# Reordering the side work of a gated cross-attention kernel: scaling first, banks freed earlier, weights and mask rows moved

**Profile.** How to read it: one execution, slowest core, us unless ns; L and a number is a source line. 1 busy time by engine, 2 the same in 40 slices (tenths; PEclk the granted TensorE clock), 3 DMA queues, 4 the chain that set the end, 5 groups by cost and what they waited for, 6 DMA issues and landing times.

```text
span 674.1 us, 16818 instructions; the slowest of 8 cores (663.8 to 674.1 us)
## 1 busy us (share of the span) xinstructions
PE 631.2 (94%) x6754; PEld 473.2 (70%) x6754; DVE 447.7 (66%) x853; ACT 465.0 (69%) x621; POOL 517.8 (77%) x345
## 2 busy tenths in 40 slices
PE   5899999999999999989998997999999978889997
PEld 4456777767777777767776675787777777757886
DVE  5687666666665665654788755446666777789944
ACT  3697777778777665765876675657776977646633
POOL 6589889889888876886898897769997744758820
PEclk9999999999999999999999999899999999969999
DMA  8689999999999999999999999999999983334000
GB/s 249 190 165 217 216 238 182 225 210 246 227 223 214 206 239 180 169 249 227 232 209 245 206 233 193 233 194 251 239 223 198 225 195 117 74 75 174 2 1 4
DMA packets 370477, 128.04 MB, mean 190 GB/s; under 512 B 354432, under 2 KB 360928, under 8 KB 370016
## 3 DMA queue, kind: packets, MB, share of 16 engines
q1 hardware_dynamic: 358304, 105.20, 83.3%
q10 hardware_dynamic: 12096, 21.77, 12.6%
HBM read 36.43 MB, written 0.11 MB: 54 GB/s over the span
## 4 chain that ended last, share of the span: by engine, by line
PE 51%; DMA 13%; POOL 11%; DVE 9%; issue 8%; SPq 4%; ACT 3%; POOLq 0%; DVEq 0%; ACTq 0%
PE ps L774 17%; PE ps L635 7%; PE ps L637 7%; PE ps L636 6%; DMA W<-work 4%; DMA W<-third_probabilities 4%; DMA W<-W 3%; POOL third_probabilities L583 3%; POOL W L583 3%; PE ps L975 3%; POOL work L583 3%; SPq L426 3%; PE ps L1020 2%; DVE tile_score_maxima L1449 2%; PE ps L953 2%
## 5 line engine op out<-in xcount | busy, mean ns | idle before, releaser
L1449 DVE TENSOR_REDUCE tile_score_maxima<-ps 128x1 f32<-128x1500 f32 x112 | 192.4, 1718 | 144.3 <-PE ps L637 144.3
L774 PE MATMUL ps<-context_rows,W 128*128 128x128 bf16 (+1 forms) x2688 | 251.2, 220 | 11.3 <-DMA W<-work 5.4
L774 PEld LDWEIGHTS ps<-context_rows,W 128*128 128x128 bf16 (+1 forms) x2688 | 211.1, 96 | 19.6 <-issue 10.4
L774 PE MATMUL ps<-context_rows_low,W 128*128 128x128 bf16 x1344 | 165.4, 218 | 0.0
L1134 ACT ACTIVATE work<-ps,minus_maxima 128x1500 f32<-128x1500 f32 x75 | 113.2, 1509 | 67.3 <-DVE minus_maxima L1456 67.3
L583 POOL TENSOR_TENSOR work<-work 128x1500 bf16<-128x1500 f32 x38 | 116.2, 3057 | 31.0 <-ACT work L1144 26.0
L583 POOL TENSOR_TENSOR third_probabilities<-third_probabilities 128x1500 bf16<-128x1500 f32 x37 | 112.4, 3038 | 35.8 <-ACT third_probabilities L1144 32.4
L774 PEld LDWEIGHTS ps<-context_rows_low,W 128*128 128x128 bf16 x1344 | 130.2, 97 | 5.9 <-issue 1.4
L635 PE MATMUL ps<-context_T,queries_outputs 128*128 128x500 bf16 x336 | 128.7, 383 | 1.8 <-DVE rcol L1514 1.6
L583 POOL TENSOR_TENSOR W<-work,x_rows 128x1500 bf16<-128x1500 f32 x37 | 112.7, 3045 | 20.8 <-ACT x_rows L1144 15.1
L637 PE MATMUL ps<-context_T,queries_outputs 128*128 128x500 bf16 x336 | 128.5, 382 | 0.0
(11 more groups left out here) (279 smaller groups left out, 926.5 us busy)
## 6 DMA issues: line engine op xcount, KB each, us to landing
context_rows<-in_ctx_rows ACTq DMA_DIRECT2D x42, 256.0 KB, 4.0
context_T<-in_ctx_T ACTq DMA_DIRECT2D x42, 250.0 KB, 4.3
W<-in_W SPq DMA_DIRECT2D x3, 768.0 KB, 6.0
M_N_split<-in_V SPq DMA_DIRECT2D x1, 2048.0 KB, 8.1
context_rows<-in_ctx_rows SPq DMA_DIRECT2D x6, 256.0 KB, 7.9
context_T<-in_ctx_T SPq DMA_DIRECT2D x6, 250.0 KB, 7.3
queries_outputs<-M_N_split SPq DMA_DIRECT2D x32, 46.9 KB, 2.1
W<-in_W SPq DMA_DIRECT2D x5, 256.0 KB, 5.1
```

Source lines behind the costliest of these rows:

```text
L774: last = pe.matmul(outputs_of(tau), v[0:n, a, c, :], cx_part(b % 2, low, slice(C * c, C * (c + 1)))[0:n], start=a + c + low == 0, stop=a = ...
L1449: dve.tensor_reduce(m_raw[:, tau % 4:tau % 4 + 1], scores_of(tau), mybir.AxisListType.XY, ALU.max, negate=True).then_inc(sem("m_raw"), 1)
```

**Old kernel.**

- median of 3 runs: 678.55 us (677.26 to 704.35)
- profiled execution's own time: 675.84 us
- its span on the slowest core: 674.1 us (cores 663.8 to 674.1)
- TensorE busy: 631.2 us, 94%
- GpSimd, ScalarE, VectorE busy: 517.8, 465.0, 447.7 us
- mean granted TensorE clock per core: 0.987 to 0.992 of full
- attention loop: about 42 to 556 us
- first experts and keys: about 556 to 594 us
- second attention and experts: about 594 to 674 us

**Task.**

```python
x = x + tanh(g_xattn[0]) * _L0_xattn_ref(layernorm(x), ctx, ctx, Wq, bq, Wk, bk, Wv, bv, Wo, bo)   # 16 heads of 64
x = x + tanh(g_ffn[0])   * _L0_ffn_ref(layernorm(x), Wg, W1, b1, W2, b2)     # 8 experts, each takes its top k tokens of ALL
x = x + tanh(g_xattn[1]) * _L1_xattn_ref(layernorm(x), ctx, ctx, mask, w_q, w_k, w_v, w_o)         # 16 heads of 8, masked
x = x + tanh(g_ffn[1])   * _L1_ffn_ref(layernorm(x), Wr, W1, W2)             # 8 experts, 2 per token, silu
```

**Change tried.**

- In the loop VectorE does the low halves, the slot's work and the lone steps right behind the next tile's scaling, ahead of the next maximum, and not at the end of the step. ScalarE does the outputs' high half and the slot's work between the exponential and the probabilities' high half. GpSimd splits a piece of context ahead of the tile's low half.
- The bank of a projection is free once its first reader is done (`g_read`), that of a mean once it is subtracted (`g_centred`).
- Five loads of W1 (256 KB each) leave the loop and come behind its last transpose, ahead of W2.
- Eleven copies of mask rows (107x1500 bf16 each) leave VectorE and become DMAs on the SyncE queue; five stay on ScalarE. The key rows behind them wait for all sixteen.
- The second sigmoids are spread over four steps, and `shift(0)` no longer waits for all stacked queries.

```diff
--- before.py
+++ after.py
@@ -62,21 +62,21 @@
          22: ("project", 0), 28: ("project", 1), 29: ("mean", 0), 30: ("var", 0), 33: ("router", 0),
          42: ("project", 2), 49: ("project", 3), 50: ("mean", 1), 51: ("var", 1), 53: ("router", 1)}
 RELEASED_BY = {"query": ("q_lo", FIRST + 1), "fold": ("fold_lo", 1), "output bias": ("ob_r", 1), "output bias column": ("ob", 1),
-               "project": ("g_x1", 1), "mean": ("g_sq", 1), "var": ("g_sd", 1), "router": ("g_ez", 1)}
+               "project": ("g_read", 1), "mean": ("g_centred", 1), "var": ("g_sd", 1), "router": ("g_ez", 1)}
 
 
 VECTOR_AT = {62: (("inverse", 0, 0),), 63: (("inverse", 0, 1),), 64: (("inverse", 0, 2),), 65: (("inverse", 0, 3),),
              66: (("scale", 0, 0),), 68: (("sigmoid", 0, 0),), 69: (("sigmoid", 0, 1),), 70: (("sigmoid", 0, 2),),
              71: (("sigmoid", 0, 3),),
              104: (("inverse", 1, 0), ("inverse", 1, 1)), 105: (("inverse", 1, 2), ("inverse", 1, 3)), 106: (("scale", 1, 0),),
-             108: (("sigmoid", 1, 0), ("sigmoid", 1, 1)), 109: (("sigmoid", 1, 2), ("sigmoid", 1, 3))}
+             108: (("sigmoid", 1, 0),), 109: (("sigmoid", 1, 1),), 110: (("sigmoid", 1, 2),), 111: (("sigmoid", 1, 3),)}
 PIECES = 4
 MASK_AT, KEEP_AT, KEEP_ROWS_AT, LANES_AT, MOVE_AT = 0, 4, 12, 40, 76
 
 LOWS = 3
 CT_LOAD, CX_LOAD = (0, 1, 2), (4, 5, 6)
 CT_LOW, CX_LOW = (-1, 0, 1), (3, 4, 5)
-W1_EARLY = {52: 0, 59: 1, 66: 2, 73: 3, 80: 7}
+W1_FIRST = (0, 1, 2, 3, 7)
 LOW_T, LOW_X = NK // LOWS, KC * C // LOWS
 
 
@@ -92,9 +92,8 @@
 MERGE = (5, 6)
 OWN_MOVE = 0
 MASK_ROWS = ((16, 0, 16), (48, 16, 16), (80, 32, 16), (99, 48, 8))
-MASK_BY_VECTOR = {TILES - 3: ((0, 0), (0, 1)), TILES - 2: ((0, 2), (0, 3))}
 MASK_BY_SCALAR = {TILES - 3: ((0, 4), (0, 5), (0, 6), (0, 7), (1, 2))}
-MASK_LAST = tuple((1, j) for j in (0, 1, 3, 4, 5, 6, 7))
+MASK_BY_DMA = ((0, 1, 2, 3), (0, 1, 3, 4, 5, 6, 7))
 KEY_SEMS = 2
 MASKED = -float(2 ** 100)
 LANES = 16
@@ -426,12 +425,11 @@
                 sp.dma_start_transpose(turned[tau % RING][:, 0], prob_rows[tau % RING][0]).then_inc(sem(f"turned_hi{tau % RING}"), 16)
                 sp.wait_ge(sem("p_lo"), tau + 1)
                 sp.dma_start_transpose(turned[tau % RING][:, 1], prob_rows[tau % RING][1]).then_inc(sem(f"turned_lo{tau % RING}"), 16)
-                if tau in W1_EARLY:
-                    sp.wait_ge(sem("fold_lo"), 8)
-                    sp.wait_ge(sem("ob_mm"), 1)
-                    e = W1_EARLY[tau]
-                    sp.dma_start(W1[:, e], W1_d[:, e]).then_inc(sem("ld_W1"), 16)
-
+
+            sp.wait_ge(sem("fold_lo"), 8)
+            sp.wait_ge(sem("ob_mm"), 1)
+            for e in W1_FIRST:
+                sp.dma_start(W1[:, e], W1_d[:, e]).then_inc(sem("ld_W1"), 16)
             sp.wait_ge(sem("pv_mm"), TILES - 2)
             sp.dma_start(W2[:, 0:3], W2_d[:, 0:3]).then_inc(sem("ld_W2a"), 16)
             sp.wait_ge(sem("pv_mm"), TILES - 1)
@@ -440,8 +438,18 @@
             sp.dma_start(W1[:, 4:7], W1_d[:, 4:7]).then_inc(sem("ld_W1b"), 16)
             sp.dma_start(W2[:, 6:E], W2_d[:, 6:E]).then_inc(sem("ld_W2c"), 16)
 
+            sp.wait_ge(sem("g_proj"), OWN_PART)
+            sp.wait_ge(sem("shift_ones"), 1)
+            sp.wait_ge(sem("mbias"), 1)
             for b in range(OWN_B):
-                sp.wait_ge(sem(f"ks_mask{b}"), T1)
+                if b:
+                    sp.wait_ge(sem("rows_turned"), 1)
+                for j in MASK_BY_DMA[b]:
+                    sp.dma_start(ks[0:KS_ROWS, b, j], mask_rows[0:KS_ROWS, :]).then_inc(sem("masks_moved"), 16)
+
+            sp.wait_ge(sem("ks_mask"), STEPS1 - sum(map(len, MASK_BY_DMA)))
+            sp.wait_ge(sem("masks_moved"), 16 * sum(map(len, MASK_BY_DMA)))
+            for b in range(OWN_B):
                 sp.wait_ge(sem("kv_lo"), 3 * (b + 1))
                 for j in range(T1):
                     tau = T1 * b + j
@@ -573,6 +581,12 @@
                     pool.memset(v[:, NK:KC * P], 0.0).then_inc(sem("padded"), 1)
 
             for g in range(1 - LEAD, TILES):
+                piece = low_piece(g, CT_LOW)
+                if piece:
+                    context_T_low(*piece)
+                piece = low_piece(g, CX_LOW)
+                if piece:
+                    context_rows_low(*piece)
                 tau = g + LEAD - 1
                 if tau < TILES:
 
@@ -591,12 +605,6 @@
                     pool.wait_ge(sem("shift_ones"), 1)
                     link(pool.tensor_scalar(keep[:, 1:2], keep[:, 0:1], 0.0, None, ALU.is_ge))
                     pool.tensor_scalar(repk[:, :], rep[:, :], keep[:, 1:2], None, ALU.mult).then_inc(sem("repk"), 1)
-                piece = low_piece(g, CT_LOW)
-                if piece:
-                    context_T_low(*piece)
-                piece = low_piece(g, CX_LOW)
-                if piece:
-                    context_rows_low(*piece)
 
             pool.wait_ge(sem("p_lo"), TILES)
             pool.wait_ge(sem("pv_mm"), TILES)
@@ -891,7 +899,7 @@
             key_or_value(2)
             group(OWN_GROUP, "router")
             pe.wait_ge(sem("g_ez"), OWN_GROUP + 1)
-            pe.wait_ge(sem("ld_W1"), 16 * len(W1_EARLY))
+            pe.wait_ge(sem("ld_W1"), 16 * len(W1_FIRST))
 
             def up0(e):
                 if e >= 2:
@@ -1148,7 +1156,7 @@
                 b, j = part
                 act.wait_ge(sem("g_proj"), OWN_PART)
                 act.wait_ge(sem("shift_ones"), 1)
-                act.activation(ks[0:KS_ROWS, b, j], mask_rows[0:KS_ROWS, :], ACT.Copy).then_inc(sem(f"ks_mask{b}"), 1)
+                act.activation(ks[0:KS_ROWS, b, j], mask_rows[0:KS_ROWS, :], ACT.Copy).then_inc(sem("ks_mask"), 1)
 
             def outputs_high(p):
 
@@ -1180,6 +1188,11 @@
                 tau = g + LEAD - 1
                 if tau < TILES:
                     exponentials(tau)
+                if g >= 2 and g % 2 == 0:
+                    outputs_high(g // 2 - 1)
+                if g >= 1 and g % 2 and g // 2 in SLOTS:
+                    use_slot(g // 2)
+                if tau < TILES:
                     probabilities_high(tau)
                     piece = low_piece(tau, CT_LOAD)
                     if piece and piece[0] > 1:
@@ -1192,10 +1205,6 @@
                 for k in range(2 * g + 16, 2 * g + 18):
                     if BEFORE_SECOND_TILE <= k < H:
                         query_high(k)
-                if g >= 2 and g % 2 == 0:
-                    outputs_high(g // 2 - 1)
-                if g >= 1 and g % 2 and g // 2 in SLOTS:
-                    use_slot(g // 2)
                 for part in MASK_BY_SCALAR.get(g, ()):
                     copy_mask(part)
 
@@ -1268,8 +1277,8 @@
                 act.activation(o1[64 * (j % 2):64 * (j % 2) + VW, b, j // 2, :], bank(6, R1, VW), ACT.Copy
                                ).then_inc(sem("b_ev"), 1)
 
+            shift(0)
             act.wait_ge(sem("qs_lo"), T1 // 2)
-            shift(0)
             for tau in range(STEPS1):
                 j, b = tau % T1, tau // T1
                 if tau >= 2:
@@ -1413,14 +1422,16 @@
                 dve.wait_ge(sem("g_proj"), j + 1)
                 dve.wait_ge(sem("tanh"), 1)
                 dve.wait_ge(sem("ld_x"), 16)
-                link(dve.tensor_scalar(part_of(sq, j), part_bank(j), ob[:, :], gates[:, 0:1], ALU.add, ALU.mult))
+                dve.tensor_scalar(part_of(sq, j), part_bank(j), ob[:, :], gates[:, 0:1], ALU.add, ALU.mult).then_inc(sem("g_read"), 1)
+                dve.wait_ge(sem("g_read"), j + 1)
                 dve.tensor_tensor(part_of(xT, j), part_of(xT, j), part_of(sq, j), ALU.add).then_inc(sem("g_x1"), 1)
 
             def group(part, i, piece=0, pieces=PIECES):
 
                 if part == "centre":
                     dve.wait_ge(sem("g_mean"), i + 1)
-                    link(dve.tensor_tensor(group_of(xn, i), group_of(xT, i), group_bank(i), ALU.subtract))
+                    dve.tensor_tensor(group_of(xn, i), group_of(xT, i), group_bank(i), ALU.subtract).then_inc(sem("g_centred"), 1)
+                    dve.wait_ge(sem("g_centred"), i + 1)
                     dve.tensor_tensor(group_of(sq, i), group_of(xn, i), group_of(xn, i), ALU.mult).then_inc(sem("g_sq"), 1)
                 if part == "inverse":
                     dve.wait_ge(sem("g_sd"), i + 1)
@@ -1500,13 +1511,6 @@
                 for part, i, piece in VECTOR_AT.get(g, ()):
                     group(part, i, piece)
 
-            def copy_mask(part):
-
-                b, j = part
-                dve.wait_ge(sem("g_proj"), OWN_PART)
-                dve.wait_ge(sem("shift_ones"), 1)
-                dve.tensor_copy(ks[0:KS_ROWS, b, j], mask_rows[0:KS_ROWS, :]).then_inc(sem(f"ks_mask{b}"), 1)
-
             raw_maxima(0)
             for k in range(4, BEFORE_SECOND_TILE):
                 query_low(k)
@@ -1516,6 +1520,13 @@
             minus_maxima(0)
             raw_maxima(1)
             minus_maxima(1)
+            def rest_of(g):
+
```

(20 more changed lines are left out.)

**Predicted.** The prediction took TensorE, with thin slack behind it, to bound the attention loop. Gains of 6 + 4 + 2 less 1.5 us, about 10.5 us, gave 668 us, range 659 to 680.

**After the run.** Slower: a run takes 17.3% more time than it did.

The changed kernel takes 796.0 us (median of 4 runs) against 689.69 us for the kernel before in the same comparison; the ratio is 1.1732, 95% interval 1.1683 to 1.1781. It is slower by 17%, or about 117 us; the profiled span is 794.5 us where it was 674.1 us, 120 us more. (Runs in which one die's cores had a lower granted clock and a longer time, here two of the four of before and one of the four of the changed kernel, are left out of every ratio; the medians include them.)

A forecast was written before the change was run, and what follows sets the result against it.

The forecast's parts named there:

- The sum of the forecast: Whole kernel: 6 us from W1 loads, 4 from VectorE's order, 2 from mask copies, less 1.5 on ScalarE, about 10.5 us faster.
- worst case: Second attention's start: mask moves ahead of key rows take 43 us, first score tile some 16 us late, about 688 us.
- The W1 loads behind the loop: Attention loop, SyncE queue: moving five W1 loads behind the last transpose gives back about half of 12 to 13 us, 6 us.
- The forecast's own count of what was missing there: Attention loop, 285 to 435 us: windows hold about 140 matmuls fewer than the even rate, some 12 to 13 us.
- The new order: Small work reordered: VectorE's group norm and sigmoid and mask steps win 4 us; ScalarE's later high half costs 1 to 2.
- The mechanism of the loss: Attention loop, ScalarE: high half waits behind transposed outputs every second tile, about 1.3 us later; charged 1 to 2 us.
- The win on VectorE: Group norm: scaling first wins most of about 4 us, as much again in steps near 545; 4 us taken for both.
- The mask copies off VectorE's chain: Behind the loop, ahead of the expert sum: without the copies the sum waits for the last expert; about 2 us won.
- the weight loads would have 12 us and need 6: Behind the loop: W1 loads have some 12 us before TensorE needs them, enough by the 6 us such loads took.

**Why the prediction was wrong.**

It forecast 668 us (659 to 680) and the kernel takes 796.0.

**The main cause.** A DMA of 107 partition rows was carried by one of the core's 16 DMA engines: the DMA share stands at 0.06, a sixteenth, while the moves alone are under way. Eleven such moves, 3.53 MB in all (11 x 107 rows x 3000 bytes), need from 555.8 to 705.5 us, 24 GB/s. The key rows of the second attention wait for them in the same queue, and TensorE waits 123.9 us for the key rows. With 112 rows in each move the share is 1.02 to 1.05 and the kernel takes 676.7 us (ratio to before 0.9992); with 122 rows it is 0.13 and the time is 742.8 us; with the mask moves as the only change it is 796.97 us.

One, two and all engines at 107 = prime, 122 = 2 x 61 and 112 = 7 x 16 rows fit a rule by divisors. Neither the row count nor the bytes decide: both rise from 107 to 112 to 122, and the times go 796, 677, 743. The Trainium skill, "DMA: Bandwidth & Descriptors", section "Why a DMA increments its semaphore by 16 and not by 1", states such a rule: the copy uses the largest number of engines up to 16 that divides the size of the slowest dimension on both sides, with 127 partitions on one engine as an example. All three row counts agree with it; they would also agree with the largest power of two in the count, which no run here rules out. The same page gives about 27 GiB/s for one engine under "Specifications"; here one moved 25 GB/s.

**The step that failed: the cost of the eleven mask moves.** The sum of the forecast (6 + 4 + 2 less 1.5 us) charged nothing for them. Its worst case priced them: "if they run at the 75 GB/s of the key-row moves, they take 43 us", and the kernel 688 us. The place of the wait was right, and so was the order in the queue; the rate was not. The moves ran at a third of it, took 150 us, and what was priced at 688 became 796. The 75 GB/s was read from moves of 16 rows, and it was no rate of the engines: in the kernel before the queue issued three such moves of 48 KB in 1.92 us (570.78 to 572.70), which makes 75 GB/s by itself, with the engines' share at 0.4 (590 to 600 us). There is also a slip in the sum: 3.53 MB at 75 GB/s are 47 us and not 43.

**The W1 loads behind the loop, forecast to give back 6 us: right within the noise.** With them in the loop and the masks on VectorE the ratio is 1.0086, with them behind it 0.996: 8.5 us, 3 to 14 by the intervals. Over the windows from 285 to 435 us that the forecast counted, a core had 1515 matmuls with the loads in the loop and 1592 with them behind it, on average of the eight cores, 6.9 us at the even rate of 167 in 15 us. The traced execution with the loads in the loop was one of the longer ones of its kernel, so that this may be somewhat high. The forecast's own count of what was missing there, 140, is 151 when its ten windows are added up. The gain is there in the slow kernel too, but the next item takes most of it back: its last transpose is issued at 543.5 us on average of the cores, before it was 544.9.

**The new order, forecast to win 4 us on VectorE and to lose 1 to 2 us on ScalarE: wrong in its sum.** With masks and W1 as before, the rest was 0.9% slower (0.2 to 1.5), 6 us. The mechanism of the loss was named, ScalarE's high half behind the transposed outputs, but it costs 8 us (3 to 13) and not 1.5: with ScalarE's order put back, the ratio falls from 0.996 to 0.9843. ScalarE's waits for those outputs are 61.5 us in 50 waits with the new order, 14.6 us in 10 with the old, and 21.6 us in 14 in the kernel before. The win on VectorE was probably sized too large. In the group norm the time between two scalings fell from 6.3 to 5.7 us, and not by 4; taking W1's 1.3% from the 1.6% of that last kernel leaves about 2 us for VectorE, GpSimd and the banks together, if the effects add. No run measured these by themselves, and 2 us are less than the intervals can tell from nothing.

**The mask copies off VectorE's chain, forecast to win 2 us: not seen.** From the own rows' first norm to the end of the expert sum it took 25.0 us (555.80 to 580.76) where it had been 23.7 (559.29 to 583.03). VectorE was free, but the sum then waited for TensorE's experts, and these for the weights. From the last transpose to the end it took 123.2 us on average of the cores with the copies on VectorE and all else of the change kept, and 124.1 us with moves of 112 rows: the moves won nothing here. The forecast said that the weight loads would have 12 us and need 6. In the kernel with moves of 112 rows the chain that ended last shows the load at 9.67 us, and TensorE's first experts after it in a stretch whose granted clock is 0.50:

```profile
550.56 9.67 DMA W<-in_W
560.37 3.73 PE ps L911 x16
```

**What to carry to other kernels.**

Before a copy is given to a DMA, look at its row count: eleven moves of 107 rows ran at 24 GB/s, and of 112 rows, with padding that nobody reads, at 138 GB/s or more with weight loads beside them. In a profile a DMA share that stands at 0.06 or 0.13 through an otherwise empty stretch was the mark of one or two engines at work. Take the rate for a new transfer from one of the same row count, not of the same row length, and not from small moves that may be paced by their queue. And an in-order engine should not be made to wait for another's late result ahead of work that starts the next pipeline stage, even if it seems to have idle time: that cost about 8 us here on ScalarE (3 to 13), as much as the best part of the change won.

**What the runs showed of the hardware that was not expected.**

- DMA moves of 107, 122 and 112 rows of 3000 bytes within the core's memory ran on one, two and all engines: shares 0.06, 0.13 and 1.02 to 1.05, at 25, 50 and 237 to 377 GB/s (the last with weight loads among them; 138 GB/s for the mask rows alone, from first issue to last landing).
- A queue with moves of few engines also stops issuing: the eleven instructions took 122 us of the SyncE queue with 107 rows, 72 us with 122 and 8.5 us with 112.
- TensorE's granted clock was 0.50 from 600 us to the end of the wait. After it ended at 709 us the stretch 710 to 720 had 0.67, 720 to 730 had 0.80 and the rest 1.00. The second attention and what follows took 85.4 us from the first score tile (709.07 to 794.5), about the 86 us of before (588.05 to 674.1). That does not show the low clock to be cheap: the kernel before had 0.67 too, from 590 to 600, and the averages over the whole part are 0.93 and 0.94.
